# Sparse attention: splitting rotated queries and keys into bf16 parts on GpSimd instead of VectorE, from SBUF copies made by ScalarE

## The edit

`split3` runs on GpSimd, first for the queries, then for the keys, after its memset and while the other engines go on to the compressed attention. Its source is no longer PSUM: ScalarE copies the four banks of rotated queries into `rest` and the two banks of rotated keys into `restk` (both views of `pt0`), and `split3` works in place there. TensorE signals each bank of transposes by itself, and before the chunks it waits for ScalarE's copies (`rT_copied`, `kT_copied`) and no longer for the parts (`prep_ready`). On ScalarE the query copies stand between the copies of the unrotated queries and the square root of the normalisation, the key copies between the ReLUs of the compression and the normalisation's eight activations. SyncE's wait for the parts, and its stores, are unchanged. The lines that only name and count the semaphores are left out of the diff.

```diff
@@ -1102,18 +1102,18 @@
...
 
-def split3(own, eng, parts, rest, src):
-
-    eng.tensor_copy(parts[0], src).then_inc(own.sem, 1)
-    eng.wait_ge(own.sem, own.next())
-    eng.tensor_tensor(rest, src, parts[0], ALU.subtract).then_inc(own.sem, 1)
-    eng.wait_ge(own.sem, own.next())
-    eng.tensor_copy(parts[1], rest).then_inc(own.sem, 1)
-    eng.wait_ge(own.sem, own.next())
-    eng.tensor_tensor(rest, rest, parts[1], ALU.subtract).then_inc(own.sem, 1)
-    eng.wait_ge(own.sem, own.next())
-    eng.tensor_copy(parts[2], rest).then_inc(own.sem, 1)
-    eng.wait_ge(own.sem, own.next())
+def split3(own, eng, parts, rest, src, apart=None):
+    def step(ins):
+        ins.then_inc(own.sem, 1)
+        eng.wait_ge(own.sem, own.next())
+        if apart:
+            eng.sem_inc(apart, 1)
+
+    step(eng.tensor_copy(parts[0], src))
+    step(eng.tensor_tensor(rest, src, parts[0], ALU.subtract))
+    step(eng.tensor_copy(parts[1], rest))
+    step(eng.tensor_tensor(rest, rest, parts[1], ALU.subtract))
+    step(eng.tensor_copy(parts[2], rest))
 
@@ -2178,6 +2178,7 @@
...
         rd = sb("rd", [P, A.NK, 4, NH, 1])
+        restk = pt0[0:DK, 0:T]
         kbT = pt0[:, 4608:4608 + 2 * W64].rearrange("p (v n) -> p v n", v=2)
@@ -2413,12 +2414,21 @@
...
                 pool.sem_inc(s["const"], 1)
-                split, kvl = cur(pool, "split", "kv_grouped")
+                split, kvl, rTc, kTc = cur(pool, "split", "kv_grouped", "rT_copied", "kT_copied")
                 A.pool_cursors(pool)
-                with loop(pool, BATCH, (split, 1), (kvl, 1), *A.pool_totals(NH, True)) as b:
+                with loop(pool, BATCH, (split, 1), (kvl, 1), (rTc, 4), (kTc, 2), (own, 10),
+                          *A.pool_totals(NH, True)) as b:
                     pool.wait_ge(s["kv_grouped"], kvl.next())
...
                     pool.memset(pt1[:, 0:4096], 0.0).then_inc(s["pc_zeroed"], 1)
+                    pool.wait_ge(s["rT_copied"], rTc.next(4))
+                    pool.sem_inc(apart, 1)
+                    split3(own, pool, [a[:, :, :] for a in QpT], rest, rest, apart)
+                    pool.sem_inc(s["prep_ready"], 1)
+                    pool.wait_ge(s["kT_copied"], kTc.next(2))
+                    pool.sem_inc(apart, 1)
+                    split3(own, pool, [a[:, :] for a in KpT], restk, restk, apart)
+                    pool.sem_inc(s["prep_ready"], 1)
                     pool.wait_ge(s["split"], split.next())
@@ -2566,7 +2576,7 @@
...
                             mm = pe.transpose(bank(j)[:, c * P:(c + 1) * P], Of[:, h * 4 + c, k * P:(k + 1) * P], identf[:, :])
-                    mm.then_inc(s["rT_ready"], 1)
+                        mm.then_inc(s["rT_ready"], 1)
                     if done:
@@ -2589,10 +2599,12 @@
...
                         mm = pe.transpose(bank(4 + c // 4)[0:DK, c % 4 * P:(c % 4 + 1) * P], Ok[:, c, :], identf[:, :])
-                    mm.then_inc(s["kT_ready"], 1)
+                        if c % 4 == 3:
+                            mm.then_inc(s["kT_ready"], 1)
                     pe.wait_ge(s["ck_taken"], ckt.next())
                     pe.sem_inc(apart, 1)
-                    pe.wait_ge(s["prep_ready"], prep.next(2))
+                    pe.wait_ge(s["rT_copied"], rTc.next(4))
+                    pe.wait_ge(s["kT_copied"], kTc.next(2))
                     pe.sem_inc(apart, 1)
@@ -2652,6 +2664,7 @@
...
                 own = Cursor(act, A.s["own_act"])
+                rTr, kTr = cur(act, "rT_ready", "kT_ready")
                 act.wait_ge(s["const"], 1)
@@ -2692,6 +2705,10 @@
...
                             act.copy(QTf[:, k, h * 512:(h + 1) * 512], bank(j)).then_inc(s["qT_copied"], 1)
+                        for j in range(4):
+                            k, h = j // 2, j % 2
+                            act.wait_ge(s["rT_ready"], rTr.next())
+                            act.copy(rest[:, k, h * 512:(h + 1) * 512], bank(j)).then_inc(s["rT_copied"], 1)
                     if done:
@@ -2701,6 +2718,9 @@
...
                                        .broadcast_to([P, KV, 2, NB - 1]), ACT.Relu, bias=b1[:, 1:2]).then_inc(s["hid_done"], 1)
+                        for h in range(2):
+                            act.wait_ge(s["kT_ready"], kTr.next())
+                            act.copy(restk[:, h * 512:(h + 1) * 512], bank(4 + h)[0:DK, :]).then_inc(s["kT_copied"], 1)
                     if done:
@@ -2755,7 +2775,7 @@
...
                 batches(act, body, (tr, 4), (tokr, 8), (qTr, 4), (hidr, 2), (csub, 2 * NT), (isub, NT), (ptr, 5 * NT), (ptu, 3 * NT),
-                        (ofr, NT), (ocr, NT), (grw, 1), (OTr, 4), (var, 1), (lnr, 1), (own, 1), *A.act_totals(NH, True))
+                        (ofr, NT), (ocr, NT), (grw, 1), (OTr, 4), (var, 1), (lnr, 1), (own, 1), (rTr, 4), (kTr, 2), *A.act_totals(NH, True))
 
@@ -2765,7 +2785,6 @@
...
                 OWN_CHUNKS = 1 + NT * (3 + 7 + 2) - 2
-                rTr, kTr = cur(dve, "rT_ready", "kT_ready")
                 dve.wait_ge(s["const"], 1)
@@ -2945,9 +2964,6 @@
...
                 def parts():
-                    dve.wait_ge(s["rT_ready"], rTr.next())
-                    split3(own, dve, [a[:, :, :] for a in QpT], rest, PS[:, 0:KD * T].rearrange("p (k t) -> p k t", k=KD))
-                    dve.sem_inc(s["prep_ready"], 1)
                     dve.wait_ge(s["ck_ready"], ckr.next())
@@ -2964,9 +2980,6 @@
...
                     ins.then_inc(s["ck_taken"], 1)
-                    dve.wait_ge(s["kT_ready"], kTr.next())
-                    split3(own, dve, [a[:, :] for a in KpT], rest[0:DK, 0, :], PS[0:DK, 4 * 512:4 * 512 + T])
-                    dve.sem_inc(s["prep_ready"], 1)
 
```

More of the change, by code:

```diff
@@ L2223, in nsa_stage @@
         eps5 = sb("eps5", [P, 1])
-        names = ("const cdma x_loaded x_again tok_copied LN_ready transposed xT_copied tok_ready tok_taken kv_stored kv_loaded kv_grouped qT_ready qT_copied "
+        names = ("const cdma x_loaded x_again rT_copied kT_copied tok_copied LN_ready transposed xT_copied tok_ready tok_taken kv_stored kv_loaded kv_grouped qT_ready qT_copied "
                  "kb_ready kb_taken hid_ready hid_done ck_ready ck_taken rows_ready "
@@ L2429, in _ @@
                 pc = A.pc
-                (xl, trc, tokt, qTc, rop, prep, kvl, kbt, hidd, ckt, csub, isub, cexp, ptc, ofc, oct_, msr, mixed, OTc, outt) = cur(
-                    pe, "x_loaded", "xT_copied", "tok_taken", "qT_copied", "rope_done", "prep_ready", "kv_grouped", "kb_taken",
+                (xl, trc, tokt, qTc, rop, rTc, kTc, kvl, kbt, hidd, ckt, csub, isub, cexp, ptc, ofc, oct_, msr, mixed, OTc, outt) = cur(
+                    pe, "x_loaded", "xT_copied", "tok_taken", "qT_copied", "rope_done", "rT_copied", "kT_copied", "kv_grouped", "kb_taken",
                     "hid_done", "ck_taken", "c_sub", "i_sub", "c_exp", "pt_copied", "of_copied", "oc_taken", "ms_ready", "mixed",
@@ L2642, in _ @@
                 prepare(False)
-                batches(pe, body, (xl, 16), (trc, 4), (tokt, 8), (qTc, 4), (rop, 1), (prep, 2), (kvl, 1), (kbt, 1), (hidd, 2),
+                batches(pe, body, (xl, 16), (trc, 4), (tokt, 8), (qTc, 4), (rop, 1), (rTc, 4), (kTc, 2), (kvl, 1), (kbt, 1), (hidd, 2),
                         (ckt, 1), (csub, 2 * NT), (isub, NT), (cexp, 2 * NT), (ptc, 5 * NT), (ofc, NT), (oct_, NT), (msr, NT),
@@ L2997, in _ @@
                 parts()
-                batches(dve, body, (xa, 16), (tokc, 1), (kvl, 16), (rTr, 1), (kTr, 1), (kbr, 1), (ckr, 1),
+                batches(dve, body, (xa, 16), (tokc, 1), (kvl, 16), (kbr, 1), (ckr, 1),
                         (csr, 2 * NT), (isr, NT), (zer, 1), (iexp, NT), (ptr, 5 * NT), (ocr, NT), (gr, 1), (outr, 4), (std, 1),
-                        (own, A.OWN_HEAD * NH + 25 + OWN_CHUNKS), *A.dve_totals(NH, True)[:-1])
+                        (own, A.OWN_HEAD * NH + 15 + OWN_CHUNKS), *A.dve_totals(NH, True)[:-1])
 def mla_stage(nc, x_in, h_out, r_out, scratch, w):
```

## The program it belongs to

```python
qkv = x @ w_qkv                                    # q, k, v per token
ck = relu(kb @ k_cw1 + k_cb1) @ k_cw2 + k_cb2      # compressed keys: one per block of 16 tokens
cv = relu(vb @ v_cw1 + v_cb1) @ v_cw2 + v_cb2
csim = einsum('bhgnd,bhjd->bhgnj', q, ck) * SCALE  # compressed attention: q is not rotated
c_out = einsum('bhgnj,bhjd->bhgnd', softmax(csim), cv)
imp = softmax(csim.mean over the group)            # importance of each block
sel_idx = top_k(imp, 8)
rq, rk = _rope(q, pos), _rope(k, pos)              # rotated, for the two attentions below
f_out = attention of rq over the chosen blocks of rk, v
s_out = attention of rq over a window of 64 of rk, v
out = gates[0] * c_out + gates[1] * f_out + gates[2] * s_out
return out @ w_out
```

## Where the time went without the edit

| | |
|---|---|
| time, median of 3 runs | 6190.37 us (6181.09 to 6199.17) |
| the profiled execution's own time | 6189.88 us |
| its span in the trace | 6188.0 us |
| granted TensorE clock, mean | 0.882 |
| TensorE (matmul) busy | 5016.3 us, 81% |
| VectorE (DVE) busy | 4339.3 us, 70% |
| ScalarE (ACT) busy | 2756.6 us, 45% |
| GpSimd (POOL) busy | 1190.8 us, 19% |

### Its profile

The page is one execution under the profiler, slowest core; times in us unless marked ns, Lnnn a source line. Parts: engine busy times, 40 slices in busy tenths (PEclk is TensorE's granted clock), DMA queues, the critical chain, the costliest instruction groups (busy, mean ns, idle before and its releaser), DMA issues. The chain is left out here.

```text
span 6188.0 us, 142529 instructions
## 1 busy us (share of the span) xinstructions
PE 5016.3 (81%) x47932; PEld 3233.3 (52%) x47932; DVE 4339.3 (70%) x8754; ACT 2756.6 (45%) x4162; POOL 1190.8 (19%) x2987
## 2 busy tenths in 40 slices
PE   4887788788878869948996997899799486686799
PEld 2555555555555545534664665566466344454455
DVE  3888788688878845548767876877877366566455
ACT  2554455345445522114663664465366353453321
POOL 2111000111111010022430441243044121222100
PEclk8888788888888879979997998999899698898999
DMA  2443344344334420020102112010110111112300
GB/s 77 95 99 82 100 100 96 91 94 97 87 100 99 95 81 7 14 72 16 29 22 57 28 26 61 17 29 21 50 30 24 54 50 63 46 45 68 98 14 14
DMA packets 220581, 363.32 MB, mean 59 GB/s; under 512 B 59556, under 2 KB 133300, under 8 KB 218820
## 3 DMA queue, kind: packets, MB, share of 16 engines
q1 hardware_dynamic: 220100, 356.78, 21.9%
HBM read 136.03 MB, written 66.65 MB: 33 GB/s over the span
## 5 line engine op out<-in xcount | busy, mean ns | idle before, releaser
L966 ACT ACTIVATE n_PT<-n_PS 128x1024 f32<-128x1024 f32 (+1 forms) x768 | 778.1, 1017 | 317.6 <-PE n_PS L865 147.2
L728 POOL TENSOR_SCALAR_AFFINE_SELECT n_PT<-n_PT 128x256 f32<-128x256 f32 (+2 forms) x2048 | 653.1, 346 | 850.8 <-ACT n_PT L966 805.4
L1026 DVE TENSOR_REDUCE n_mp<-n_PS 128x1 f32<-128x512 f32 (+3 forms) x1536 | 738.3, 550 | 111.3 <-PE n_PS L817 75.6
L1529 PE MATMUL s_PS<-s_RX,s_RB 64*128 64x192 f32 x4096 | 552.6, 425 | 136.2 <-DVE s_E L1923 74.6
L1529 PEld LDWEIGHTS s_PS<-s_RX,s_RB 64*128 64x128 f32 x4096 | 454.6, 248 | 262.0 <-issue 156.3
L1026 DVE TENSOR_REDUCE a_mp<-a_PS 128x1 f32<-128x512 f32 (+3 forms) x768 | 381.2, 552 | 188.2 <-PE a_PS L817 168.1
L1767 ACT ACTIVATE s_E<-s_PS 128x512 f32<-128x512 f32 x512 | 278.4, 596 | 464.5 <-PE s_PS L1518 463.9
L252 PE MATMUL m_ps<-m_xT,m_W 128*128 128x512 f32 x1024 | 464.5, 596 | 2.5 <-DVE m_Wd L431 2.5
L817 PE MATMUL n_PS<-n_KT,n_QT 112*128 112x512 bf16 (+3 forms) x1536 | 425.3, 340 | 46.0 <-DMA n_QT<-n_mst 16.8
L1923 DVE TENSOR_TENSOR s_E<-s_E,s_PS 128x512 f32<-128x512 f32 x512 | 332.9, 681 | 171.1 <-ACT s_Btok L1778 170.3
L883 PE MATMUL n_PS<-n_PT,n_Vst 128*9 128x128 f32 x12288 | 411.6, 274 | 34.3 <-POOL n_PT L728 25.5
(11 more groups left out here) (483 smaller groups left out, 10264.1 us busy)
## 6 DMA issues: line engine op xcount, KB each, us to landing
s_CS<-s_AK SPq DMA_DIRECT2D x1024, 128.0 KB, 2.4
s_tauB<-s_tau_rows SPq DMA_DIRECT2D x272, 128.0 KB, 2.5
n_QT<-n_mst SPq DMA_DIRECT2D x128, 128.0 KB
n_q_parts<-n_Qp SPq DMA_DIRECT2D x48, 256.0 KB
n_QT<-n_q_parts SPq DMA_DIRECT2D x128, 96.0 KB
s_DR<-s_decays SPq DMA_DIRECT2D x512, 3.0 KB
s_DW<-s_decays SPq DMA_DIRECT2D x512, 3.0 KB
s_xs_rows<-s_Y SPq DMA_DIRECT2D x4, 2048.0 KB, 7.8
```

Of the source, the lines that this page charges most:

```text
L728: return self.pool.affine_select(out=x, in_=x, compare_op=ALU.is_ge, fill=0.0, base=base, pattern=[[0, n] for n in shape[:-1]] + [[sign, s ...
L966: act.activation(self.PT[g % 2][:, u, 0:n], self.ubuf(at)[:, 0:n], ACT.Exp).then_inc(self.s["P_taken"], 1)
L1026: ins = dve.tensor_reduce(self.mp[:, k0 // 4, 0, i:i + 1], bank[:, col:col + kn * P], AX, ALU.max)
L1529: mm = pe.matmul(GB[1 - k % 2][:, hh, c, :], RB[q][r, t:t + P], RX[q][r, 2 * k + c, :], start=True, stop=True)
```

## A guess before measuring

The prediction took the chain from the compression's hidden layer through compressed keys and VectorE's key split to TensorE's first scores as the bound: 6190.4 - 20.4 - 8.5 + 3 = 6164.5 us, predicted as 6165, between 6153 and 6182.

## Measured

New time over old: 0.9961, so close to no change.

| | before | after |
|---|---|---|
| time, median of 9 runs each | 6186.9 us (6169.4 to 6199.2) | 6162.9 us (6153.5 to 6171.3) |
| ratio, 95% interval | | 0.9961 (0.9948 to 0.9975) |
| span of the profiled execution | 6188.0 us | 6169.4 us |

The change makes the kernel 24 us faster (6186.9 - 6162.9), by the interval between 15 and 32 us. The engines' totals, from part 1 of the page of after: VectorE has 50 us less work than before, GpSimd 85 us more.

A forecast was written before the change was run, and what follows sets the result against it.

The forecast's parts named there:

- The key split, forecast 20.4 us: Between compressed values and first scores: VectorE's key split, 5.1 us, leaves the path in four batches, saving 20.4 us.
- TensorE's late start in the second and third batch: First scores start late while query stores fill the DMA engines; GpSimd releases those later, saving 8.5 us, less certain.
- the 19 or so of the forecast: GpSimd's query split: two subtractions at about 4.0 us and three casts; with keys at half, 28 us together.
- The query split costs the path nothing: Before the compressed keys: VectorE's 9.5 us query split is hidden, as VectorE then still waits 0.67 us for TensorE.
- ScalarE's copies cost nothing that shows: Six 0.6 us copies on ScalarE, ready about when the first exponential is due; 3 us taken off, shared with GpSimd beside VectorE.
- GpSimd and VectorE hold each other up: GpSimd's splits beside VectorE's work: 3 us taken off over four batches, shared with ScalarE's copies.
- The strongest way to the other side: SBUF contention during 30 us of each batch and moved stores return 6 to 8 us a batch: about 6192 us; slower 0.05.

## Afterwards

### Why the prediction was right in its total and wrong in two of its terms

The prediction said 6165 us, between 6153 and 6182; measured were 6162.9 us, 24 us below the 6186.9 of before (ratio 0.9961, 0.9948 to 0.9975). The main cause is the one it named first: the 5.1 us in which VectorE split the keys no longer stands between the compressed values and the first scores of each batch. With the key split alone put back on VectorE the kernel took 6178.9 us and the ratio to before was 0.9997 (0.9987 to 1.0006), so nothing measurable was left; with the query split alone put back it still took 6165.5 us (0.9968), 20 of the 24 us. The traces of the same two kernels credit the key split with 13 of 19 us between the batches, so it is the larger part by both.

- **The key split, forecast 20.4 us: right in its mechanism, but only 10.3 us arrive by the trace.** Per batch the way from the first compressed key to the first scores shrank from 11.3, 15.7, 14.9 and 11.3 us to 7.5, 14.6, 12.8 and 7.9. Two things took the rest: the pair of small operations of VectorE on the compressed values, which stood still beside GpSimd's split (1.64, 1.92, 0.78 and 1.93 us where it had taken 0.42, 4.6 us in all), and TensorE's later start in two batches (5.2 us).
- **TensorE's late start in the second and third batch, forecast to vanish for 8.5 us: wrong.** The step that failed reads the 4.8 and 4.0 us of before as the work of the query stores. About 4 us of it is the price of TensorE's jump to the top of its loop: with both the stores of the parts and the store of the result held back, so that none was in flight at the jump, it was still 4.5 and 4.2 us late. In the first and fourth batch, which it enters without that jump, the first scores follow within 0.6 us in every run, in the fourth batch of before with the DMA engines full of the same stores. And the stores did not move out of the way but up to the jump. GpSimd needed 14.5 us for the query split and not the 19 or so of the forecast (its subtractions took the 4.1 us expected, its casts 1.9 us where the estimate left about 3.6), so that in the second batch the query stores went out at 3269.4 us, the very moment at which TensorE was let go. And with the key split gone TensorE is let go 0.5 to 0.8 us behind the issue of the 1 MB store of the result, where it came 11 us and more behind it before. The wait grew to 7.4 and 6.6 us. With the query stores held back it was 5.9 and 5.3 us. With the key split alone put back it was 4.1 and 5.3 us, though the DMA engines were 98 to 100% busy with the stores of the parts, so the amount of store traffic alone doesn't make the wait long. The Trainium skill, in Runtime: NRT & Kernel Launch, Instruction fetch mechanics, says that a taken branch to a target outside the loaded window forces a DMA fetch before the engine goes on; by that rule, the trace agrees: four packets on instruction queues are all that the DMA engines carried in the bare wait, and in all fourteen waits the scores start 2.5 to 3.2 us after a 16 KB packet on one of these queues.
- **The query split costs the path nothing: wrong, it held the path up for 5.0 us.** The forecast took it from the fourth batch, in which VectorE, done with the split, waited 0.67 us for TensorE, and from a wait of 0.16 us in the second. The second reading was wrong: those 0.16 us end on VectorE's own query split, and TensorE had been done for 1.5 us. The first was right for its batch, and only because TensorE ran at a granted clock of 0.50 (1.2 GHz) there. In the first batch, at 0.88, TensorE was done at 2741.56 us and VectorE reached the compressed keys only at 2745.03, 3.5 us later. The whole way from the last layer of the compression to the first compressed key (stretch A) shrank by 9.1 us in four batches. The 4.2 us beyond the split are TensorE's own: in the third and fourth batch of before it ran at 0.50 throughout, and after the change at 1.00 and 0.79. No run shows that the change did this. With the split off VectorE the stretch took 2.9 to 3.7 us in 18 of the 20 batches of the five kernels that had it so, and 5.3 in the other two, again at 0.50 (before: 4.8 to 6.3).
- **ScalarE's copies cost nothing that shows.** Its table load ended at 4334.6 us, 2.4 us before the first exponential.
- **GpSimd and VectorE hold each other up: right as a risk, but not spread over 30 us.** The forecast took off 3 us for this and ScalarE; 4.6 us were measured, in one pair of operations of 64 elements a partition. When GpSimd began its splits only behind that pair, it took 0.42 us again and the kernel 6148.4 us (ratio 0.9947), though other operations of VectorE were then held up by up to 3.3 us: those had room.
- **The strongest way to the other side** had 6 to 8 us come back in each batch, from this and from the moved stores. Something of both happened, but 9.8 us came back in all four batches together (4.6 and 5.2).

So the forecast of the late starts was off by 13.7 us (8.5 to be saved, 5.2 lost), and 9.1 us came that nobody forecast, 4.2 of them from the clock. The two have opposite signs, and that the total came out so near is partly luck.

The chunks' own length, 362.4 us before and 368.6 us after, is no effect of the change that these runs show: it goes with the granted clock of the batch (92.3 to 93.0 us at 0.83, 87.8 to 89.8 at 0.89 to 0.90, with GpSimd busy or not), and in the kernel with the query stores held it was 356.5 us.

### What to carry to other kernels

Work moved to GpSimd is paid for where VectorE's next critical operation meets it, so place it by time and not only by dependence: one added wait, that let VectorE finish its critical pair first, took 4.6 us of standing still off that pair and, as the stores came later too, 5.4 us off TensorE's late starts. The ratio went from 0.9961 to 0.9947, though these two intervals overlap. An overlap read from one batch holds at that batch's clock only; look at the same stretch in every batch, and at what each wait ends on, before calling an operation hidden. Where an engine jumps back in its loop, the start behind the jump is late in itself (about 4 us here), so don't credit a change with removing that. Ask also what is in flight at that moment: the longest waits, 5.3 to 7.6 us, were those with the 1 MB store of the result issued at the jump or just ahead of it.

### What the runs showed of the hardware that was not expected

- Some short operations of VectorE waited until a GpSimd operation on SBUF had ended: a pair of multiplications of 128x64 f32 by one column took 1.93 us and not 0.42 beside a cast of 1.89 us, and an operation on two tensors in SBUF, 128x56, took 3.48 us and not 0.22 behind a subtraction of 4.08 us. Operations of VectorE that read PSUM beside the same GpSimd work kept their times (128x252 beside it: 0.47 to 0.48 us with and without), and so did a reduction of 128x64 f32 in SBUF (0.21 us). The Trainium skill, SBUF — State Buffer, Who interferes with whom, puts this down to a port pair that the two engines share, which VectorE needs with two inputs in SBUF beside a GpSimd instruction that reads SBUF, and in its two-port modes, which casts and multiplications by a column can enter when their operands allow it. Of these modes it says: "Whoever issues first gets the shared pair for the whole instruction; the other **fully blocks** (not throttle)". By that rule, the traces agree in both directions: with the query split back on VectorE, GpSimd's subtraction of the keys, begun while VectorE's cast ran, took 2.88 us for its usual 2.11.
- TensorE's jump back to the top of its loop cost 4.2 to 4.5 us with the DMA engines free, 3.9 to 5.3 us in seven of the twelve waits with stores going out, and 5.3 to 7.6 us in the five with the store of the result issued at the jump or up to 0.8 us ahead of it. A 16 KB instruction packet begins 1.5 us into the wait with the engines free and up to 5.1 us into it with stores, and the scores start 2.5 to 3.2 us later. What those later microseconds are made of, and which stores delay the packet, stays open, and no kernel without the jump was run.
